# Near edges multiplied on VectorE instead of GpSimd, with a new order of tasks and loads and the zero matmuls placed one by one

## The edit

The outputs are computed by the same arithmetic. `near_edges(n)`, one product of 128x512 f32 a graph, moves from GpSimd's list to VectorE's, where it stands beside `conv_residual(n)` and `split_convT(n)`. The loads are issued in another order: adj(0) first, xT(1), xT(2) and adj(1) ahead of x(0), conv2 later. The 16 zero matmuls at the start become 13, and 14 single ones are put between tasks of the first graph. The task lists of TensorE, ScalarE, VectorE and GpSimd get another order throughout; of those lists the diff below shows the first part, and the later part is of the same kind.

```diff
@@ -272,31 +272,31 @@
             def load_conv2():
                 sp.dma_start(conv2_w, conv2).then_inc(ready["conv2_loaded"], 16)
 
+            load_adj(0)
+            load_xT(0)
+            load_rows()
             load_consts(0, D, "w0_hom")
-            load_xT(0)
-            load_adj(0)
-            load_adjT(0)
-            load_rows()
             load_consts(D, START["ident"], "w0_het")
             load_consts(START["ident"], LAYER_START, "front_const")
+            load_adjT(0)
+            load_xT(1)
+            load_xT(2)
+            load_adj(1)
             load_x(0)
-            load_xT(1)
-            load_adj(1)
+            load_x(1)
+            load_adj(2)
             load_adjT(1)
-            load_x(1)
             load_consts(LAYER_START, SPLIT_START, "layer_const")
-            load_xT(2)
-            load_adj(2)
+            load_adjT(2)
             load_split(0)
-            load_adjT(2)
+            load_xT(3)
             load_x(2)
+            load_split(1)
+            load_split(2)
             load_conv2()
-            load_split(1)
-            load_xT(3)
             load_adj(3)
             load_adjT(3)
             load_x(3)
-            load_split(2)
             for g in range(BATCH):
 
                 sp.wait_ge(ready["result"], T * (g + 1))
...
@@ -376,13 +376,6 @@
                 pool.wait_ge(moments_ready[k], T * (g + 1))
                 inverse_root(moments[k][:, :, 1], var_eps[k][:], var_eps_ready[k], rstd[k][:], rstd_ready[k], EPS / 4 if k == 2 else EPS, g)
 
-            def near_edges(n):
-
-                pool.wait_ge(ready["near"], n + 1)
-                pool.wait_ge(loaded["adjT"][n], 16)
-                wait(pool, "nmp_p", n)
-                pool.tensor_tensor(nearT[:], near[:], adjT_in[:, n].rearrange("p t n -> p (t n)"), ALU.mult).then_inc(ready["nearT"], 1)
-
             def residual_conv(n):
 
...
@@ -401,6 +394,7 @@
                 pool.tensor_tensor(x1_b2[:], x1[:, n], row("b2_row"), ALU.add).then_inc(ready["x1_b2"], 1)
 
             setup()
+            masks(0)
             degree_norm(0)
             batch_norm_roots()
             scaled_ident()
@@ -413,41 +407,36 @@
             layer_norm(0, 1)
             layer_norm(1, 0)
             split_conv2(0)
-            masks(0)
-            degree_norm(3)
+            split_conv2(1)
+            split_conv2(2)
             residual_conv(0)
             residual_bias(1)
-            split_conv2(1)
-            split_conv2(2)
+            self_loops(2)
             split_conv2(3)
-            near_edges(0)
             layer_norm(1, 1)
             layer_norm(0, 2)
+            degree_norm(3)
             layer_norm(2, 0)
-            self_loops(2)
+            self_loops(3)
+            residual_bias(2)
             residual_conv(1)
-            masks(1)
-            residual_bias(2)
-            near_edges(1)
             layer_norm(1, 2)
             layer_norm(0, 3)
+            masks(1)
+            residual_conv(2)
             layer_norm(2, 1)
...
@@ -643,157 +632,157 @@
             front_exp(0)
             front_het(1)
             front_hom(1)
+            degree(2)
             front_gate(1)
             front_gate(2)
-            degree(2)
             keep_hT(0)
-            split_weights(0)
+            front_het(2)
             front_exp(1)
             hidden(0)
             front_hom(2)
-            front_het(2)
+            split_weights(0)
             split_weights(1)
+            split_weights(2)
+            keep_x2T(0)
             split_conv2(0)
             split_conv2(1)
+            conv1_out(0)
+            keep_hT(1)
             split_conv2(2)
-            keep_x2T(0)
             split_conv2(3)
+            squares(0)
+            front_exp(2)
+            round_factors(0)
             degree(3)
-            keep_hT(1)
-            conv1_out(0)
-            front_het(3)
-            squares(0)
-            round_factors(0)
+            hidden(1)
...
@@ -945,6 +934,13 @@
                     dve.scalar_tensor_tensor(out=dst[:], in0=dst[:].bitcast(F32), scalar=const(low), in1=src[:], op0=ALU.mult,
                                              op1=ALU.subtract).then_inc(ready["dist_split"], 1)
 
+            def near_edges(n):
+
+                dve.wait_ge(ready["near"], n + 1)
+                dve.wait_ge(loaded["adjT"][n], 16)
+                wait(dve, "nmp_p", n)
+                dve.tensor_tensor(nearT[:], near[:], adjT_in[:, n].rearrange("p t n -> p (t n)"), ALU.mult).then_inc(ready["nearT"], 1)
+
             def conv_residual(n):
                 dve.wait_ge(ready["conv2_p"], n + 1)
...
@@ -1069,121 +1065,125 @@
             front_mix(1)
             front_relu(1)
             front_elu(1)
+            setup_edges()
+            gin_out(0)
             split_weights(0)
-            gin_out(0)
             gin_norm(0)
             front_norm(1)
+            split_weights(1)
             split_x2T(0)
-            split_weights(1)
+            front_mix(2)
+            front_relu(2)
             embeddings(0)
             split_c1(0)
-            front_mix(2)
             split_factors(0)
-            front_relu(2)
             front_elu(2)
             gin_out(1)
-            setup_edges()
-            gin_norm(1)
+            near_edges(0)
             conv_residual(0)
             split_convT(0)
             split_nmpT(0)
-            split_x2T(1)
+            gin_norm(1)
+            split_weights(2)
             half_state(0)
             reset_state(0)
-            split_weights(2)
+            split_x2T(1)
             gru_difference(0)
             gru_out(0)
             enter_moments(0)
             split_c1(1)
             embeddings(1)
             enter_norm(0)
-            front_norm(2)
             split_factors(1)
             split_x3T(0)
             front_mix(3)
             split_queries(0)
             split_keys(0)
-            conv_residual(1)
-            front_relu(3)
+            front_norm(2)
             shift(0, 0)
             shift(0, 1)
-            front_elu(3)
+            conv_residual(1)
+            near_edges(1)
             split_convT(1)
             shift(0, 2)
             shift(0, 3)
+            front_relu(3)
+            front_elu(3)
+            shift(0, 4)
+            split_nmpT(1)
...
-            keep_turned(1, 7)
-            split_queries(2)
             conv_residual(3)
             split_convT(3)
+            near_edges(3)
+            split_queries(2)
+            split_keys(2)
+            split_nmpT(3)
+            finish_norm(0)
+            divide(1)
+            half_state(3)
...
@@ -1515,161 +1515,175 @@
                     last = pe.matmul(att[:, N + t * D:N + (t + 1) * D], oT_all[:, t * P:(t + 1) * P], const("wo"), start=True, stop=True)
                 last.then_inc(ready["wo_p"], 1)
 
-            warm(16)
+            warm(13)
             project_hom(0)
+            warm(1)
+            warm(1)
+            warm(1)
+            warm(1)
             project_het(0)
             front_aggregate(0)
             project_hom(1)
             project_het(1)
             project_het(2)
             front_aggregate(1)
+            project_hom(2)
             gin_aggregate(0)
+            warm(1)
+            warm(1)
+            warm(1)
             gin_hidden(0)
-            project_hom(2)
             gin_out(0)
-            project_hom(3)
             project_het(3)
+            warm(1)
+            warm(1)
+            warm(1)
+            warm(1)
+            front_aggregate(2)
             turn_x2(0)
-            front_aggregate(2)
+            warm(1)
+            warm(1)
+            warm(1)
+            message(0)
+            embed(0)
             gin_aggregate(1)
-            embed(0)
-            message(0)
+            conv2_hi_hi(0, 0)
             gin_hidden(1)
-            conv2_hi_hi(0, 0)
             conv2_hi_hi(0, 1)
             conv2_hi_lo(0, 0)
+            conv2_hi_lo(0, 1)
             distances(0)
             gin_out(1)
-            conv2_hi_lo(0, 1)
             conv2_lo_hi(0, 0)
             conv2_lo_hi(0, 1)
+            reset_x(0)
             near_sum(0)
             state_x(0)
-            turn_x2(1)
-            reset_x(0)
             gates_conv(0)
             gates_near(0)
+            turn_x2(1)
+            project_hom(3)
             update(0)
+            prime_score()
             front_aggregate(3)
             embed(1)
+            turn_y2(0)
             message(1)
-            turn_y2(0)
             conv2_hi_hi(1, 0)
             conv2_hi_hi(1, 1)
+            turn_x3(0)
             conv2_hi_lo(1, 0)
...
```

More of the change, by code:

```diff
@@ L653, in _ @@
             front_hom(2)
-            front_het(2)
+            split_weights(0)
             split_weights(1)
+            split_weights(2)
+            keep_x2T(0)
             split_conv2(0)
             split_conv2(1)
+            conv1_out(0)
+            keep_hT(1)
             split_conv2(2)
-            keep_x2T(0)
```

(233 more changed lines are left out.)

64 lines of the change are left out of this document (21 added, 43 removed).

## The program it belongs to

```python
# layer 0: normalised aggregation, gate, elu
norm  = power(sum(adj, -1) + 1e-6, -0.5)
f_hom = (adj @ ((x @ theta) * norm)) * norm
f_het = x @ W_h
gate  = sigmoid(x @ W_t + b_t)
x = layernorm(x + elu(gate * f_hom + (1 - gate) * f_het))
# layer 1: GIN
h = (1 + eps) * x + adj @ x
x = layernorm(x + relu(h @ W1 + b1) @ W2 + b2)
# layer 2: convolution of 17 taps, near messages, GRU
x_conv = relu(bn2(conv17(relu(bn1(conv1(x))))) + x)
s = x @ w_se.T + b_se
dist = sq[:, :, None] + sq[:, None, :] - 2 * s @ s.T
A = exp(-dist) * adj                      # "near" times the adjacency
x_nmp = A @ relu(x @ w_msg.T + b_msg)
x = layernorm(x + gru(concat(x_conv, x_nmp), x))
# layer 3: attention of 8 heads, masked by adj, with a bias adj * W_e per head
x = layernorm(x + attention(x, adj) @ W_o)
```

## Baseline

| | before |
|---|---|
| time, median of 3 runs | 156.44 us (156.3 to 156.58) |
| the profiled execution's own time | 156.66 us |
| its span on the slowest core (core 4), first to last instruction | 154.8 us |
| spans of the 8 cores | 152.4 to 154.8 us |
| mean granted TensorE clock, cores 0, 1, 7 / cores 4, 5, 6 | 0.977 to 0.978 / 0.956 to 0.957 |
| PE (TensorE matmul) busy | 134.8 us, 87% |
| DVE (VectorE) busy | 106.3 us, 69% |
| ACT (ScalarE) busy | 97.8 us, 63% |
| POOL (GpSimd) busy | 68.4 us, 44% |
| HBM read | 6.05 MB, nearly all in the first 25 us at about 300 GB/s |

### Its profile

The page is one execution under the profiler, slowest core; times in us unless marked ns, Lnnn a source line. Parts: engine busy times, 40 slices in busy tenths (PEclk is TensorE's granted clock), DMA queues, the critical chain, the costliest instruction groups (busy, mean ns, idle before and its releaser), DMA issues.

```text
span 154.8 us, 3248 instructions; the slowest of 8 cores (152.4 to 154.8 us)
## 1 busy us (share of the span) xinstructions
PE 134.8 (87%) x1089; PEld 115.4 (75%) x1089; DVE 106.3 (69%) x364; ACT 97.8 (63%) x227; POOL 68.4 (44%) x98
## 2 busy tenths in 40 slices
PE   6875975894999999999999999999989997999740
PEld 2463953793999989896999789998958876689320
DVE  6047386699648897777867668897387895579441
ACT  3354376792146568998889699998927846456300
POOL 1047727695700591040117102035999349990202
PEclk9999699999599999999999999999999999999965
DMA  2799992000000000000000000000000000000200
GB/s 45 196 297 299 305 326 96 4 2 0 0 0 4 2 0 0 4 0 2 4 0 0 0 6 0 0 4 2 0 34 0 4 0 0 0 4 2 72 0 34
DMA packets 4052, 6.78 MB, mean 44 GB/s; under 512 B 450, under 2 KB 2372, under 8 KB 3908
## 3 DMA queue, kind: packets, MB, share of 16 engines
q1 hardware_dynamic: 4036, 6.57, 13.9%
HBM read 6.05 MB, written 0.52 MB: 42 GB/s over the span
## 4 chain that ended last, share of the span: by engine, by line
PE 66%; DVE 10%; issue 7%; DMA 5%; POOL 4%; SPq 3%; ACT 2%; POOLq 1%; DVEq 0%
PE layer_bank_b L1330 11%; PE turn_bank L1470 7%; DMA xT_in<-in_xT 5%; PE score_bank L1446 5%; PE att_bank L1497 4%; PE node_bank L1292 3%; PE node_bank L1277 3%; SPq L248 2%; PE turn_bank L1260 2%; PE node_bank L1285 2%; PE layer_bank_a L1361 2%; PE turn_bank L1476 2%; PE node_bank L1218 2%; POOL rstd L314 1%; PE layer_bank_b L1212 1%
## 5 line engine op out<-in xcount | busy, mean ns | idle before, releaser
L312 POOL TENSOR_SCALAR var_eps<-moments 128x2 f32<-128x2 f32 x16 | 4.4, 274 | 60.8 <-DVE moments L870 60.7
L1031 DVE CUSTOM_DVE_ANT_0 weights<-score_bank,mask 128x256 f32<-128x256 f32 x44 | 16.4, 419 | 3.8 <-issue 2.3
L1470 PE MATMUL turn_bank<-consts,weights 128*128 128x128 f32 x112 | 17.1, 275 | 1.1 <-ACT weightsT L624 0.4
L607 ACT ACTIVATE score_bank<-adj_in,minus_we 128x512 f32<-128x512 f32 x22 | 14.9, 688 | 3.0 <-DVE k_lo L1008 1.7
L615 ACT ACTIVATE weights<-weights,lowest 128x256 f32<-128x256 f32 x32 | 14.2, 506 | 0.3 <-DVE lowest L1031 0.3
L1470 PEld LDWEIGHTS turn_bank<-consts,weights 128*128 128x128 f32 x112 | 12.6, 140 | 2.4 <-issue 1.9
L314 POOL TENSOR_TENSOR rstd<-var_eps,minus_half 128x2 f32<-128x2 f32 x16 | 11.5, 717 | 1.3
L359 POOL TENSOR_TENSOR edge<-edge,mask 128x512 f32<-128x512 f32 x10 | 11.7, 1168 | 0.8
L624 ACT ACTIVATE weightsT<-turn_bank 128x512 f32<-128x512 f32 x12 | 7.2, 596 | 6.0 <-PE turn_bank L1476 5.7
L1330 PE MATMUL layer_bank_b<-c_lo,conv_hi 128*128 128x256 f32 x68 | 10.8, 307 | 0.0
L1330 PE MATMUL layer_bank_b<-c_hi,conv_lo 128*128 128x256 f32 x68 | 9.8, 295 | 0.0
(11 more groups left out here) (236 smaller groups left out, 415.3 us busy)
## 6 DMA issues: line engine op xcount, KB each, us to landing
weightsT<-in_conv SPq DMA_DIRECT2D x1, 1088.0 KB, 12.4
adj_in<-in_adj SPq DMA_DIRECT2D x4, 256.0 KB, 7.3
adjT_in<-in_adjT SPq DMA_DIRECT2D x4, 256.0 KB, 8.2
xT_in<-in_xT SPq DMA_DIRECT2D x4, 128.0 KB, 6.6
x_in<-in_x SPq DMA_DIRECT2D x4, 128.0 KB, 8.1
consts<-in_packed SPq DMA_DIRECT2D x1, 512.0 KB, 7.8
out<-result SPq DMA_DIRECT2D x4, 128.0 KB, 1.7
consts<-in_packed SPq DMA_DIRECT2D x1, 384.0 KB, 12.9
```

The source lines that it names most:

```text
L607: act.activation(score_bank(a, h)[:], adj_in[:, a].rearrange("p t m -> p (t m)"), ACT.Copy, scale=minus_we[:, h:h + 1]).then_inc(ready["se ...
L1031: dve.tensor_tensor_reduce(out=weights[:, h % GH, cols], in0=score_bank(a, h)[:, cols], in1=bias[:, cols], scale=1.0, scalar=HUGE, op0=ALU ...
L1470: last = pe.matmul(turn_bank(a, h)[:, k * N + t * P:k * N + (t + 1) * P], weights[:, h % GH, t * N + k * P:t * N + (k + 1) * P], const("id ...
```

## Timing with the edit

New time over old: 0.9694, so faster.

| | before | after |
|---|---|---|
| time, median (4 executions each) | 156.51 us (156.3 to 156.66) | 151.69 us (151.38 to 152.04) |
| ratio, 95% interval | | 0.9694 (0.9663 to 0.9724) |
| spans of the 8 cores in the profiled execution | 152.4 to 154.8 us | 148.3 to 149.6 us |
| mean granted TensorE clock of the cores | 0.956 to 0.978 | 0.977 to 0.989 |
| busy: PE, DVE, POOL | 134.8, 106.3, 68.4 us | 135.3, 106.7, 63.7 us |

The account below looks back on a forecast made before the run. TensorE was taken as full from about 39 to 145 us, leaving the front and the clock. Loads 2, hidden wait 1 and clock about 1.5 us made 4.5 us, cut to 2.6 us: 153.8 us, range 150.8 to 156.8.

Parts of the forecast that it names:

- From 39 us on TensorE is full, so all is to be won ahead of that: TensorE, about 39 to 145 us: busy nearly without a gap, so gains lie ahead of 39 us and in the clock.
- xT(2) and adjT(1) land by 13.5 us and the chain moves forward by 2 us: Front loads: both there by 13.5 us, second aggregation bound by hom_in(1) at 14.3 us, graph 0's chain about 2 us earlier.
- The wait for dist_r shrinks by 1 us: TensorE's second gap, 2.25 us on a busy VectorE: one more convolution pass ahead of it should hide about 1 us.
- About 1.5 us of the lost clock comes back: Clock losses of 1.6 and 1.7 us behind two gaps: single zero matmuls and shorter waits keep part, about 1.5 us.
- The move of the product counts nothing: near to nearT gets 0.6 us shorter in each graph, but near_sum has other work ahead of it: counted as nothing.
- the sum: Whole kernel: 2 us of loads, 1 us of hidden wait, about 1.5 us of clock make 4.5 us; 2.6 us taken.
- The fear: Later lists may return some gain through VectorE's 2.8 us of new work and conv2 landing some 2.5 us later.
- the discount: Whole kernel: 4.5 us cut to 2.6 us, for overlapping terms and what the later lists may return.

Follow-up runs that it names:

- the kernel with 0.7 and 1.5 us of waiting between 36 and 41 us: Kernel before with new loads and zeros, split_factors(0) moved ahead of front_mix(2) and conv2_hi_lo(0, 1) ahead of distances(0); 154.29 us.

## Review

### Why the prediction had the direction and the place right and the size too small

The forecast was 153.8 us; measured were 151.69 us.

**The main cause.** The new order of the loads makes the kernel faster, through two waits at the front and through the clock behind them. With the old order of loads put back into the changed kernel it took 156.26 us, as slow as before. With only the loads changed, the old kernel went to 153.55 us. From there to 151.69 us (1.9 us) it takes the new task lists and the single zero matmuls: lists and loads without the single zeros took 152.47 us. With the old loads, lists and zeros are worth nothing. About half of the gain is the clock: the slowest core became 4.3 us shorter (154.2 to 149.9 us), but cores that had kept their clock (a mean of 0.983 or more) only 1.95 us (150.75 to 148.8 us). The other 2.3 us are there because such cores went from 3% to 75%, and the time is that of the slowest of eight. The split is an estimate, since 3% are 8 cores of 31 executions.

**"From 39 us on TensorE is full, so all is to be won ahead of that": right.** PE was busy 59.7 of the 60 us from 50 to 110 us before and 59.4 after. On core 4 the lead was 6.4 us where TensorE starts the first layer's aggregation of graph 3 (47.86 to 41.41 us), behind the GRU of graph 0, and 5.9 us where it starts the last turn of the attention's sums, close to the end (146.07 to 140.14 us). So nothing was won behind 48 us.

**"xT(2) and adjT(1) land by 13.5 us and the chain moves forward by 2 us": right in kind, too small on core 4, and one load was overlooked.** The second aggregation, of graph 1, began 3.2 us earlier there (17.01 to 13.78 us), and 2.6 us on core 2. The forecast took hom_in(1) as fixed at 14.3 us. But adj(0), the projections and adj(1) also came earlier, so it was ready at 13.7 us, and adjT(1), 0.3 us later than forecast, ended the wait. The forecast did not see the second load that TensorE waited for before, xT(3), behind conv2. Every core of before began the projection of graph 3 between 23.2 and 24.0 us, those that came to it early after a wait of up to 2.0 us. So what an earlier xT(2) wins would have been waited away there, had xT(3) stayed where it was; no run moved xT(2) alone. That the new order brings xT(3) earlier as well (in the old lists with the new loads alone, that wait is gone on all cores) is luck for the forecast.

**"The wait for dist_r shrinks by 1 us": the wait of 2.25 us went altogether.** The forecast saw only the extra convolution pass in front of it. It overlooked why VectorE was late: in the trace of before it worked beside GpSimd, which was splitting the convolution weights. From the two engines' timelines of core 4 of before:

```profile
32.63 4.40 POOL L347 TENSOR_TENSOR conv_lo<-weightsT,conv_hi 128x512 fp32r<-128x512 f32 x3
```

```profile
32.72 1.49 DVE L888 SCALAR_TENSOR_TENSOR gated<-gate_tanh,hom_het 128x256 f32<-128x256 f32 x1
34.24 1.40 DVE L891 SCALAR_TENSOR_TENSOR mixed<-gated,het 128x256 f32<-128x256 f32 x1
35.56 1.75 DVE L945 SCALAR_TENSOR_TENSOR dist_l<-dist_l,consts,factor_l 128x256 fp32r<-128x256 f32 x1
37.23 0.47 DVE L945 SCALAR_TENSOR_TENSOR dist_r<-dist_r,consts,factor_r 128x256 fp32r<-128x256 f32 x1
```

The same line of the kernel took 1.75 us beside GpSimd's and 0.47 us after it. Where split_factors(0) came earlier and the second of the two ran beside GpSimd's too, it took 1.51 us (old lists with new loads and zeros, split_factors(0) moved ahead of front_mix(2), core 0):

```profile
31.41 1.51 DVE L945 SCALAR_TENSOR_TENSOR dist_r<-dist_r,consts,factor_r 128x256 fp32r<-128x256 f32 x1
```

In the new GpSimd list three short tasks stand between the third and the fourth part of that split, and on core 4 the two dist splits took 0.49 and 0.68 us. The three long operations of before took 4.6 us; at 0.47 us each they would have taken 1.4 us, and the difference of 3.2 us, an estimate, is more than the wait. No run changed GpSimd's list alone, so how much of the wait this accounts for is not shown. The Trainium skill, "SBUF — State Buffer", section "SBUF: two separate sides", says that a VectorE operation with two SBUF inputs and a GpSimd operation that reads SBUF share one pair of ports, and that one blocks the other for a whole instruction. Both operands of these instructions are in SBUF, and the trace agrees: they took 1.40 to 1.75 us beside GpSimd's three of 1.47 us each.

**"About 1.5 us of the lost clock comes back": undersized.** The forecast read 1.6 and 1.7 us of loss from core 4's two stretches and kept half. Both came back whole: core 4 had 1.00 in both after, and no core of that execution lost clock between 7 and 142 us. On the slowest core the clock gave about 2.3 us. Against the forecast's wording, the single zeros had little part in it: taken out of the changed kernel they cost 0.8 us, and put into the old lists with the new loads they gave nothing. Mostly it was the shorter waits that kept the clock.

**"The move of the product counts nothing": right within what was measured.** With the product back on GpSimd, and everything else as changed, the kernel took 151.73 us; by the ratios to the kernel before, the move could be worth up to about 0.8 us. It is not idle, though: with the product on VectorE the stretch from the aggregation of graph 3 to the last turn of the sums took 98.7 us instead of 99.4 us, and it began about 0.5 us later.

**The step that missed is the sum.** The terms, 2 us of loads, 1 us of wait and 1.5 us of clock, summed to 4.5 us; the forecast kept 2.6 of them, since they overlap and since VectorE's new work and the later landing of the convolution weights might give some back. Measured were 4.8 us. The fear was right in kind but 0.5 us in size: from the aggregation of graph 3 to the last turn of the sums every core took 98.2 us before and 98.7 us or a little more after. The terms do overlap: on core 4 they measured 3.2 us at the second aggregation, 2.25 us of wait for dist_r and 3.3 us of clock, 8.8 us together, and its span became 6.5 us shorter (154.8 to 148.3 us). So each term was too small and the discount too large, and that the 4.5 us without it are near the 4.8 us is luck.

**What stays open.** The step from 153.55 to 151.69 us lies ahead of the aggregation of graph 3, as all of the gain does; which task of the new lists makes it was not taken apart. Of the old lists' waits, the one for dist_r and then the one for the convolution sum were removed by moving two and then three more tasks, and the kernel took 154.29 and 153.53 us, since 2.2 and 1.8 us of waiting stayed at later tasks. Cores of those kernels that kept their clock took 150.2 and 150.0 us against 148.8 us, which fits the waits that stayed. Why one core loses its clock behind a wait and another does not is not shown.

### What to carry to other kernels

Where the engine that sets the time is full in the middle of a kernel, look at its waits at the front, and price each twice: once for itself, and once for the clock that may be lost behind it on the slowest of the cores. Order the loads by the first consumer that stalls, not by graph: 1,280 KB less ahead of xT(2) and 1,600 KB less ahead of xT(3), tensors of 128 KB, were the core of a gain of 3%. Look behind the first wait for a load for the next one, since it swallows what removing the first alone would win. To see which part of a new task order wins, find a task that has the same work behind it in both orders, and compare its start. When a wait on an engine that is late is removed by moving one task, read the trace for where it comes back before counting it, and look for what makes that engine late.

### What the runs showed of the hardware that was not expected

- Cores with the same program and data of the same shape lose clock at different places, or not at all, in one execution. With the old loads in the changed kernel, core 0 kept 0.990 and took 150.0 us, core 1 had 0.962 and took 154.6 us. In the old lists with new loads and zeros, three cores had 0.987 to 0.988 and took 149.3 to 149.7 us, the other five took 151.7 to 152.5 us. What is between 1.00 and 0.5 in such a window is a mean of stretches at 2.4 and at 1.2 GHz: with the old loads in the changed kernel, core 1 had 0.67 from 25 to 33 us, and 0.50 in every part of 24 to 30 us. The Trainium skill, "TensorE: Matmul & The Clock Gate", section "What's actually happening", names these two rates as the states that are seen, with nothing between them. The traces here agree: every stretch of constant clock has 1.00 or 0.50.
- The clock also fell behind waits shorter than 2 us: the kernel with 0.7 and 1.5 us of waiting between 36 and 41 us had 0.84 on core 1 from 39 to 50 us, and 1.00 on core 0 with the same waits.
- A VectorE operation on 128x256 took 1.40 to 1.75 us instead of 0.42 to 0.47 us when both its tensors came from SBUF and GpSimd ran a subtraction of two SBUF tensors: three to four times its time. The addition `y<-node_bank,x_b` of the same size, with one tensor from PSUM, took 0.42 us beside GpSimd's product nearT (core 4 of before).
- The same product of 128x512 took 1.28 us on GpSimd and 0.66 us on VectorE (core 4, nearT).
